# Dealing the positions of a group to partitions four in a row, in a fused four-layer graph network

**Profiler page.** One profiled execution on the slowest core, in us unless ns is written; L12 is line 12 of the kernel. 1 busy time (PEld: TensorE's weight loads), 2 busy tenths in 40 slices (PEclk: granted clock), 3 DMA queues, 4 the chain that ended last, 5 costly groups with the idle time before them and its releaser, 6 DMA issues. The chain is left out here.

```text
span 9400.2 us, 136648 instructions
## 1 busy us (share of the span) xinstructions
PE 7196.1 (77%) x25919; PEld 4159.1 (44%) x25919; DVE 6318.6 (67%) x17950; ACT 4521.3 (48%) x9416; POOL 5835.3 (62%) x6504
## 2 busy tenths in 40 slices
PE   4556557999989999999899999978877667753332
PEld 3445553444444444444566666643333334431111
DVE  5777772222244445666799999988888889975554
ACT  3666663444434444555444444447763347742222
POOL 5777777777744444444455555557766556657777
PEclk7666668999999999999776776769985779975555
DMA  3333434555545554555222222228865569963332
GB/s 82 96 96 101 102 97 123 145 147 147 145 142 151 152 153 139 152 153 153 72 59 61 59 61 59 62 71 216 212 174 136 135 168 253 253 174 102 101 102 81
DMA packets 1710442, 1195.09 MB, mean 127 GB/s; under 512 B 311023, under 2 KB 1535212, under 8 KB 1710316
## 3 DMA queue, kind: packets, MB, share of 16 engines
q1 hardware_dynamic: 1554780, 956.15, 35.7%
q0 software_dynamic: 150528, 236.27, 10.7%
q10 hardware_dynamic: 5008, 1.32, 0.1%
HBM read 737.93 MB, written 464.93 MB: 128 GB/s over the span
## 5 line engine op out<-in xcount | busy, mean ns | idle before, releaser
L1427 PE MATMUL bank<-ident,gcn_summed 128*128 128x128 f32 (+1 forms) x1568 | 329.6, 349 | 1102.9 <-DVE gcn_summed L1577 1102.8
L1051 POOL DMA_INDIRECT conv_src_rows<-t_h,conv_at_src x784 | 808.3, 1031 | 305.9 <-issue 190.0
L1394 POOL DMA_INDIRECT gcn_src_rows<-t_x,gcn_at_src x784 | 810.7, 1034 | 238.9 <-issue 191.5
L1527 ACT ACTIVATE gcn_y<-bank,gcn_b 64x512 f32<-64x512 f32 (+1 forms) x392 | 268.4, 685 | 1300.4 <-PE bank L1465 1300.4
L1427 PEld LDWEIGHTS bank<-ident,gcn_summed 128*128 128x128 f32 (+1 forms) x1568 | 204.9, 163 | 1424.4 <-issue 1172.7
L1188 ACT ACTIVATE conv_phi<-bank,phi_b 128x512 f32<-128x512 f32 x588 | 404.0, 687 | 654.7 <-PE bank L1126 654.7
L692 PE MATMUL bank<-wskip,node_x1T 128*128 128x128 f32 x784 | 303.8, 491 | 506.1 <-ACT node_x1T L722 506.1
L1244 DVE SCALAR_TENSOR_TENSOR conv_hT<-bank,proj_b,conv_convT 128x512 f32<-128x512 f32 x98 | 73.6, 751 | 846.3 <-ACT conv_convT L1202 846.3
L1125 PE MATMUL bank<-conv_srcT,w_src 128*128 128x512 f32 x1176 | 606.8, 598 | 5.2 <-ACT conv_srcT L1163 3.9
L1126 PE MATMUL bank<-conv_ownT,w_own 128*128 128x512 f32 x1176 | 603.9, 595 | 0.0
L1110 PE MATMUL bank<-conv_mean,psi_w 128*128 128x512 f32 x1176 | 555.1, 594 | 2.6 <-ACT conv_convT L1202 2.6
(11 more groups left out here) (317 smaller groups left out, 20379.5 us busy)
## 6 DMA issues: line engine op xcount, KB each, us to landing
conv_inv<-inv_count SPq DMA_DIRECT2D x294, 256.0 KB
t_h<-node_h_rows SPq DMA_DIRECT2D x196, 256.0 KB
t_x<-node_x_rows SPq DMA_DIRECT2D x196, 256.0 KB, 3.7
t_h<-conv_rows SPq DMA_DIRECT2D x196, 256.0 KB
gcn_own_rows<-t_x SPq DMA_DIRECT2D x196, 256.0 KB
gcn_n_rows<-t_x SPq DMA_DIRECT2D x196, 256.0 KB
gcn_res_rows<-t_x SPq DMA_DIRECT2D x196, 256.0 KB, 3.6
node_x_rows<-x SPq DMA_DIRECT2D x98, 256.0 KB
```

The lines of the kernel that those rows point to most:

```text
L1051: pool.indirect_dma_start(rows_[:, j * D:(j + 1) * D], None, table[:, :], bass.IndirectOffsetOnAxis(ap=index[:, j:j + 1], axis=0))\
L1394: pool.indirect_dma_start(src_rows[s][:, j * wide:(j + 1) * wide], None, table[:, :], bass.IndirectOffsetOnAxis(ap=at_src[u8][:, j:j + 1], ...
L1427: last = pe.transpose(b_agg[0:wide, j * P:(j + 1) * P], summed[s][:, j * wide:(j + 1) * wide], c.ident[:, :])
```

**Old kernel.**

- time, median of 3 runs: 9419.12 us (9405.14 to 9421.19)
- profiled execution's own time: 9401.96 us
- its span: 9400.2 us
- TensorE matmul, busy: 7196.1 us (77%), 25919 instructions
- TensorE weight load, busy: 4159.1 us (44%)
- VectorE, busy: 6318.6 us (67%)
- ScalarE, busy: 4521.3 us (48%)
- GpSimd, busy: 5835.3 us (62%)
- DMA packets: 1710442, of which 1535212 under 2 KB
- packets of the queue that loads and stores use: 1554780, 956.15 MB, 35.7% of 16 engines

**Task.**

```python
def _L0_gnn_ref(...):                     # three convolutions
    def conv(h, l):
        x_i, x_j = h[dst], h[src]
        m = mlp(jnp.concatenate([x_i, x_j - x_i], axis=1), phi_w1[l], phi_b1[l], phi_w2[l], phi_b2[l])
        agg = jax.ops.segment_sum(m, dst, num_segments=n) / deg
        return mlp(agg, psi_w1[l], psi_b1[l], psi_w2[l], psi_b2[l])
    h = relu(conv(x, 0)) + x @ proj_w + proj_b
    h = relu(conv(h, 1)) + h
    return conv(h, 2)

def _L1_gnn_ref(...):                     # attention, 4 heads of 32
    a = jnp.einsum('ehd,ehd->eh', q[src], k[dst]) / jnp.sqrt(jnp.float32(D))
    # softmax of a over the edges of one dst -> sa
    rst = jax.ops.segment_sum(sa[:, :, None] * v[src], dst, num_segments=n).reshape(n, HD)
    skip = feat @ Wskip + bskip
    g = jax.nn.sigmoid(jnp.concatenate([skip, rst, skip - rst], axis=-1) @ Wgate + bgate)
    # layernorm, gamma, beta, PReLU of g * skip + (1 - g) * rst

def _gcn_layer(h, W, b, ...):             # twice in L2 (128 -> 64 -> 64), twice in L3 (128 -> 128 -> 128)
    return segment_sum((h @ W)[src] * norm[:, None], dst) + b

x = _layernorm(x + _L0_gnn_ref(...)); x = _layernorm(x + _L1_gnn_ref(...))
x = _layernorm(x + _L2_gnn_ref(...)); x = _layernorm(x + _L3_gnn_ref(...))
```

**Modification.** Position 4*p + j of a group is now row j of partition p. The four rows of a partition follow one another in DRAM, so a group's load or store has runs of 2 KB where it had 512 bytes. The tiles with a column for each position keep their order. So a transpose from rows to columns writes every fourth column of its output in PSUM, and a transpose or matmul that takes such columns as its weights reads every fourth column of SBUF. The index and scale tiles with a value for each position are laid out by the same rule, on the host and in `edge_scalars`. Indirect transfers keep their number and their size.

```diff
 def group_rows(table, first_row, g):
-    return table[bass.ds(first_row + g * GROUP, GROUP), :].rearrange("(j p) f -> p j f", p=P)
+    return table[bass.ds(first_row + g * GROUP, GROUP), :].rearrange("(p j) f -> p j f", p=P)
...
-def transpose_tiles(pe, out, rows, c):
+def of_tile(j):
+    return slice(j, GROUP, TILES)
+
+def rows_to_columns(pe, out, rows, c):
     for j in range(TILES):
-        at = slice(j * P, (j + 1) * P)
-        last = pe.transpose(out[:, at], rows[:, at], c.ident[:, :])
+        last = pe.transpose(out[:, of_tile(j)], rows[:, j * P:(j + 1) * P], c.ident[:, :])
+    return last
+
+def columns_to_rows(pe, out, columns, c):
+    for j in range(TILES):
+        last = pe.transpose(out[:, j * P:(j + 1) * P], columns[:, of_tile(j)], c.ident[:, :])
     return last
...
 # node pass
-                        transpose_tiles(pe, bank[4], x1_rows[(u - 3) % 4], c).then_inc(S["x1_turned"], 1)
+                        rows_to_columns(pe, bank[4], x1_rows[(u - 3) % 4], c).then_inc(S["x1_turned"], 1)
...
-                            pe.matmul(bank[5][:, at], x1T[s][:, at], c.wskip[:, :], start=True, stop=True)
-                            last = pe.matmul(bank[6][:, j:j + 1], x1T[s][:, at], c.gate_own[:, :], start=True, stop=True)
+                            pe.matmul(bank[5][:, j * P:(j + 1) * P], x1T[s][:, of_tile(j)], c.wskip[:, :], start=True, stop=True)
+                            last = pe.matmul(bank[6][:, j:j + 1], x1T[s][:, of_tile(j)], c.gate_own[:, :], start=True, stop=True)
...
-                        transpose_tiles(pe, bank[2], h1T[s], c)
-                        transpose_tiles(pe, bank[3], h2T[s], c).then_inc(S["h_turned"], 1)
+                        columns_to_rows(pe, bank[2], h1T[s], c)
+                        columns_to_rows(pe, bank[3], h2T[s], c).then_inc(S["h_turned"], 1)
...
 # conv passes
-                            transpose_tiles(pe, b_own, own_rows[u], c)
-                        transpose_tiles(pe, b_src, src_rows[u], c).then_inc(S["turned"], 1)
+                            rows_to_columns(pe, b_own, own_rows[u], c)
+                        rows_to_columns(pe, b_src, src_rows[u], c).then_inc(S["turned"], 1)
...
-                        transpose_tiles(pe, b_rows, convT[(u - 3) % 2] if last_layer else hT[(u - 3) % 4], c)\
+                        columns_to_rows(pe, b_rows, convT[(u - 3) % 2] if last_layer else hT[(u - 3) % 4], c)\
...
 # gcn passes (the other transposes there likewise)
-                            last = pe.transpose(b_agg[0:wide, j * P:(j + 1) * P],
+                            last = pe.transpose(b_agg[0:wide, of_tile(j)],
                                                 summed[s][:, j * wide:(j + 1) * wide], c.ident[:, :])
...
                             last = pe.transpose(b_rows[:, j * row_wide:(j + 1) * row_wide],
-                                                y[s][0:row_wide, j * P:(j + 1) * P], c.ident[0:row_wide, 0:row_wide])
+                                                y[s][0:row_wide, of_tile(j)], c.ident[0:row_wide, 0:row_wide])
...
 # attention
-                        transpose_tiles(pe, b_own, own_rows[s], c)
-                        transpose_tiles(pe, b_src, src_rows[s], c).then_inc(S["turned"], 1)
+                        rows_to_columns(pe, b_own, own_rows[s], c)
+                        rows_to_columns(pe, b_src, src_rows[s], c).then_inc(S["turned"], 1)
...
-                            cols = slice(j * P, (j + 1) * P)
+                            cols = of_tile(j)
                             pe.matmul(heads[:, j, 0:4], den[s][:, cols], c.head_pick[:, :], start=True, stop=True)
                             pe.matmul(heads[:, j, 4:8], num[s][:, cols], c.gate_heads[:, :], start=True, stop=True)
                             last = pe.matmul(heads[:, j, 8:9], own[:, cols], c.gate_own[:, :], start=True, stop=True)
...
-                        transpose_tiles(pe, b_num, num[s], c).then_inc(S["num_turned"], 1)
+                        columns_to_rows(pe, b_num, num[s], c).then_inc(S["num_turned"], 1)
...
-                            pe.matmul(b_skip[:, cols], own[:, cols], c.wskip[:, :], start=True, stop=False)
+                            pe.matmul(b_skip[:, cols], own[:, of_tile(j)], c.wskip[:, :], start=True, stop=False)
...
-                        transpose_tiles(pe, b_x1, ownT[(u - 3) % 4], c).then_inc(S["own_back"], 1)
+                        columns_to_rows(pe, b_x1, ownT[(u - 3) % 4], c).then_inc(S["own_back"], 1)
...
 # host
     def in_tiles(line):
-        return line.reshape(COLS, P).T
+        return line.reshape(GROUPS, P, TILES).transpose(1, 0, 2).reshape(P, COLS)
```

More of the change, by code:

```diff
@@ L682, in step @@
                         wait_from(pe, S["xT"], g)
-                        transpose_tiles(pe, bank[0], x_rows[u], c).then_inc(S["x_turned"], 1)
+                        rows_to_columns(pe, bank[0], x_rows[u], c).then_inc(S["x_turned"], 1)
                     g = live(i, 3)
@@ L899, in edge_scalars @@
 def edge_scalars(nc, a, c, e, r, bank):
-    QUARTER = COLS // 4
     with ExitStack() as ctx:
@@ L906, in sb @@
             return ctx.enter_context(nc.sbuf_tensor(f"scal_{name}", shape, dt))
-        line = [sb(f"line{n}", [QUARTER, 4, P]) for n in range(2)]
+        line = [sb(f"line{n}", [GROUPS, GROUP]) for n in range(2)]
         own = [sb(f"own{n}", [P, COLS]) for n in range(2)]
@@ L915, in _ @@
                 for n, row in enumerate((r.dinv2, r.dinv3)):
-                    sp.dma_start(line[n][:, :, :], row.rearrange("(b t p) -> t b p", b=4, p=P)).then_inc(S["loaded"], 16)
+                    sp.dma_start(line[n][:, :], row.rearrange("(g f) -> g f", f=GROUP)).then_inc(S["loaded"], 16)
                 sp.dma_start(weight[:, :], a["weight_tiles"]).then_inc(S["loaded"], 16)
@@ L923, in _ @@
                 for n in range(2):
-                    for b in range(4):
-                        last = pe.transpose(bank[n][:, b * QUARTER:(b + 1) * QUARTER], line[n][:, b, :],
-                                            c.ident[0:QUARTER, 0:QUARTER])
+                    for j in range(TILES):
+                        last = pe.transpose(bank[n][:, j * GROUPS:(j + 1) * GROUPS], line[n][:, of_tile(j)],
+                                            c.ident[0:GROUPS, 0:GROUPS])
                 last.then_inc(S["turned"], 1)
@@ L943, in _ @@
                 for n in range(2):
-                    last = dve.tensor_copy(own[n][:, :], bank[n][:, 0:COLS])
+                    last = dve.tensor_copy(own[n][:, :].rearrange("p (g j) -> p g j", j=TILES),
+                                           bank[n][:, 0:COLS].rearrange("p (j g) -> p g j", j=TILES))
                 link(last)
@@ L1432, in step @@
                             for j in range(TILES):
-                                last = pe.transpose(b_own[0:wide, j * P:(j + 1) * P],
+                                last = pe.transpose(b_own[0:wide, of_tile(j)],
                                                     own_rows[u][:, j * wide:(j + 1) * wide], c.ident[:, :])
@@ L1438, in step @@
                             wait_alone(pe, S["passed"], S["n_xT"], g)
-                            transpose_tiles(pe, nb_x, n_rows[u], c).then_inc(S["n_turned"], 1)
+                            rows_to_columns(pe, nb_x, n_rows[u], c).then_inc(S["n_turned"], 1)
                     g = live(i, 2)
@@ L1453, in step @@
                                 last = pe.transpose(nb_y1[:, j * out_wide:(j + 1) * out_wide],
-                                                    n_y[s][0:out_wide, j * P:(j + 1) * P], c.ident[0:out_wide, 0:out_wide])
+                                                    n_y[s][0:out_wide, of_tile(j)], c.ident[0:out_wide, 0:out_wide])
                             last.then_inc(S["n_y1_turned"], 1)
@@ L1476, in step @@
                         wait_alone(pe, S["passed"], S["n_sum_rows"], g)
-                        transpose_tiles(pe, nb_sum, n_sum[s], c).then_inc(S["n_sum_turned"], 1)
+                        columns_to_rows(pe, nb_sum, n_sum[s], c).then_inc(S["n_sum_turned"], 1)
                 run_steps(pe, step, 4, 12, 4)
```

**Predicted.** It took TensorE to bound the conv passes and attention, and VectorE, not DMA, the busiest graph-convolution stretch. 9419 + 76 (strided loads) - 25 (longer runs) = 9470 us, range 9360 to 9800 us.

**Effect.** The edit cost 2.6% of the run time.

The changed kernel takes 9656.26 us (median, 9652.72 to 9668.02) against 9416.29 us of the kernel before beside it: a ratio of 1.0259, 95% interval 1.0241 to 1.0277, so 240 us slower. The transfers did change as meant.

The account below looks back on a forecast made before the run.

Parts of the forecast that it names:

- Transfers were not what the kernel waited for: Whole kernel: TensorE paces conv and attention; VectorE is busy 616.39 of 700 us in the heaviest-traffic graph-convolution stretch.
- 2 KB runs return little, 25 us: Graph-convolution passes: longer runs lower the DMA share and give back 25 us, a tenth of 245 us VectorE idle.
- with such traffic: Three graph-convolution passes, some 2050 us, taken to resemble the stretch with DMA share 0.86 and VectorE idle 84 of 700 us.
- Each of 52 strided weight loads in the conv and attention passes costs 15 ns, 76 us in all: Three conv passes and attention: 52 loads per group reading every fourth column, 52 x 98 x 15 ns = 76 us.
- a longer load shows at once under matmuls of 4 columns: Attention's head matmuls: loads take 196 ns under matmuls of 4 columns, so any lengthening shows at once.
- the sum: Whole kernel: 9419 us plus 76 us for strided loads minus 25 us for longer runs, giving 9470 us.
- A harsher form, each load twice as long, would add 719 us: Conv passes and attention: each strided load takes twice its 141 ns, 10113 us in all; chance one in ten.
- Strided writes cost nothing: Conv passes and attention: 24 transposes per group that write every fourth column were given no cost.
- The graph-convolution passes only gain: Graph-convolution passes: only a saving from longer runs, 25 us, entered the total; strided-load costs counted only conv passes and attention.

**Why the prediction named the right cause and mis-sized it.**

**The cause: strided weight loads, above all those of attention's head matmuls.** The change is 240 us slower because TensorE's weight loads that read every fourth column of float32 data take 1.5 to 1.7 times as long (141 to 207 ns and, in the head matmuls, 192 to 330 ns). With those loads alone set back to neighbouring columns, and the 2 KB transfers and strided writes kept, the kernel took 9388.47 us against 9394.38 us before (ratio 0.9994, 0.9985 to 1.0004). With the strided loads of the head matmuls alone put into the kernel before, it took 9585.39 us (ratio 1.0202, 1.0185 to 1.0219). The attention pass went from 1755.7 to 1949.1 us, the first graph-convolution pass from 688.8 to 744.2 us, and the other passes together changed by under 5 us.

**How it shows.** A group of the attention pass has 12 head matmuls, each made of two instructions: 24 matmul instructions with 1 or 4 columns, each behind a weight load of 128 columns. Before, from the timeline (start, us, instructions in the row):

```profile
5543.95 0.39 PE L1759 MATMUL bank<-head_pick,att_den 128*128 128x4 f32 x2 [0.93 <-DVE att_z L1948]
5544.19 0.36 PE L1760 MATMUL bank<-gate_heads,att_num 128*128 128x4 f32 x2
...
5546.43 0.40 PE L1761 MATMUL bank<-gate_own,att_ownT 128*128 128x1 f32 x2
```

After:

```profile
5553.64 0.52 PE L1769 MATMUL bank<-head_pick,att_den 128*128 128x4 f32 x2
5554.03 0.61 PE L1770 MATMUL bank<-gate_heads,att_num 128*128 128x4 f32 x2
...
5558.69 0.61 PE L1771 MATMUL bank<-gate_own,att_ownT 128*128 128x1 f32 x2
```

From 5544.19 to 5546.43 there are ten steps of two, 2.24 us, or 0.112 us for one load and its matmul; from 5554.03 to 5558.69 ten steps take 4.66 us, 0.233 us each. That is 0.121 us x 24 = 2.9 us for this group. TensorE had rested before, that is stood idle: the wait of 0.93 us for VectorE in the first line is such a rest, and it is gone after.

The timelines of the pass, from 4600 us to 6200 us before and to 6400 us after, give the mean of a group: 17.41 us before and 19.35 after. Its head matmuls take 2.82 and 5.52 us, TensorE's rests 0.95 and 0 us, all else 13.64 and 13.83 us. So the head matmuls add 2.70 us, the rests give 0.95 us of it back, and 0.19 us of other work, not traced further, complete the 1.94 us; 193.4/98 = 2.0 us is the loss of the pass by group.

**In attention it is not the clock.** The granted clock over an attention stretch fell only from 0.71 to 0.67. In the two groups above, the stretches that hold the head matmuls had 1.00 before and 0.92 after, near the 2.4 GHz level both times, and a fall to 0.92 does not double a step:

```profile
5544.00:5546.50 2.50, 2.50 (x23) 2.50 (x23) 2.50 (x3) 2.47 (x5) 2.18 (x2) 1.00 0.18 52
```

```profile
5553.60:5558.90 5.30, 5.30 (x25) 5.30 (x24) 5.05 (x16) 3.48 (x9) 2.47 (x3) 0.92 0.39 118
```

At a clock of 1.00 the loads of the last conv pass's transposes back to rows went from 141 to 207 ns as well. The middle one of the three durations is the median, before and then after:

```profile
L547 PEld LDWEIGHTS bank<-ident,conv_convT x392: 138/141/143, 3614.7 to 4523.1; 128*128 128x128 f32 x196
```

```profile
L558 PEld LDWEIGHTS bank<-ident,conv_convT x392: 195/207/218, 3615.8 to 4527.3; 128*128 128x128 f32 x196
```

**In the first graph-convolution pass it is the clock, and the loads brought it down.** There it fell from 0.94 to 0.97 in stretches inside the pass to 0.80 to 0.91, and it came back to 0.95 to 0.98 when that pass alone got its plain loads back (9589.16 us, the pass 687.0 us). The timeline of after shows two matmul instructions of the same line at either level, and the stretches around them the clock, 0.50 (the 1.2 GHz level) and 1.00:

```profile
6604.08 1.97 PE L1475 MATMUL bank<-gcn_agg,gcn_w 128*64 128x512 f32 x2
...
6620.60 1.07 PE L1475 MATMUL bank<-gcn_agg,gcn_w 128*64 128x512 f32 x2
```

```profile
6604.10:6607.70 3.60, 3.60 (x6) 0.74 (x5) 2.54 (x5) 1.36 (x2) 2.17 (x3) 0.50 0.83 196
6619.60:6622.40 2.80, 2.80 (x7) 0.65 (x6) 2.63 (x5) 2.16 (x5) 0.55 (x1) 1.00 0.45 141
```

Of the 97 distances between neighbouring groups of that pass, 9 before and 36 after contain matmuls slowed wholly or in part like the first row. They are 8.5 and 8.4 us long, the others 6.51 and 6.59 us. So 27 more slowed groups, some 2 us each, make about 54 us, nearly the whole loss of 55 us. At the full clock the longer loads cost 0.08 us of a group, as TensorE's rests in it gave way, from 1.19 to 0.73 us. Why the clock fell in more groups stays open; the traces show only that TensorE rested less there.

**The prediction, point by point.**

- *Transfers were not what the kernel waited for, so 2 KB runs return little, 25 us.* The first half was right: packets fell from 1554780 to 613392 and the DMA share of the third graph-convolution pass from 0.91 to 0.80, and no pass got measurably shorter. The 25 us were too much; 2 KB runs and strided writes together, without strided loads, gave a ratio of 0.9994, with 1 inside the interval. They were a tenth of what VectorE idles over three passes "with such traffic", and the second of the three had a DMA share of only 0.54 to 0.57 before.
- *Each of 52 strided weight loads in the conv and attention passes costs 15 ns, 76 us in all.* This is the step that failed. The term was too small, and its form was wrong: the price was spread evenly over all such loads. The 24 loads of attention's head matmuls lost 193 us, 82 ns each instead of 15 (in TensorE's steps, before its rests give way, 0.11 to 0.12 us). With those alone undone attention was 4.2 us from its old time, so its other 16 cost next to nothing; the 12 of the conv passes cost at most 3.8 us. They lengthen too (141 to 207 ns), but under matmuls of more columns most of it is hidden: four transposes of 128 columns in the last conv pass took 0.44 us before and 0.47 after. The prediction had seen that a longer load shows at once under matmuls of 4 columns, and did not carry it into the sum. That 9656 us lies between its bounds of 9360 and 9800 us is luck as far as the sum goes, which had 51 us of loss where 240 were measured.
- *A harsher form, each load twice as long, would add 719 us.* A step of a load and its small matmul did double, 0.112 to 0.233 us; the loads themselves grew 1.5 to 1.7 times. The count was wrong, for the same reason: only loads that nothing covers count, and TensorE's rest takes part of them up. The pass over plain nodes, which the sum left out, shows the second half: it has 24 strided loads a group, 8 of them under matmuls of 1 column, and the conv passes began at 1435.0 us instead of 1434.9. TensorE's busy time from 50 to 1435 us rose from 791 to 837 us, all of it out of its rests.
- *Strided writes cost nothing.* Right: transposes that write every fourth column of PSUM kept their 273 ns, and the kernel that keeps all such writes beside plain loads took no longer than before.
- *The graph-convolution passes only gain; the sum has no cost for their strided loads.* Missed: the first of them lost 55 us. Eight of its twelve transposes back to rows have 64 columns, too few to cover their loads: four of them took 0.36 us before and 0.59 after. TensorE went from 82 to 92 busy of 100 us, and the lower clock made most of the loss. The third pass has as many strided loads but 128 columns under each, a clock of 1.00 and VectorE at 183.58 of 200 us; it lost nothing.

That more columns cover a longer load is read from these steps and from where the time went; no run changed the number of columns alone.

**The distance between columns.** In the kernel before, with only the loads of the head matmuls changed, every second float32 column (8 bytes apart) gave loads of 196 ns and 9401.67 us in one run, beside 9397.05 us unchanged; every fourth (16 bytes apart) gave 330 ns and 9585.39 us. The Trainium skill, Advanced Engine Details and Errata, SBUF Cachelines, has a 16-byte line in SBUF and asks for at least two hits on a line to absorb the latency of an access. This case agrees at both distances. The Trainium skill, Advanced Engine Details and Errata, PSUM Cachelines, has any access pattern that is not contiguous slow matmuls significantly. Here it did not: 273 ns with neighbouring columns and with every fourth. So the measurement decides for these float32 transposes.

**What to carry to other kernels.**

A layout that makes transfers longer pays only in a pass that waits for transfers; look at which engine is full there, not at the DMA share. When it moves the stride into TensorE, put it on the side that writes PSUM, or keep weight reads within 8 bytes of each other, and search for the loads with few columns in the matmul behind them: those show the cost where TensorE has no rest left, and matmuls of 128 columns hid most of it here. Work out such a term by load, cover and rest, pass by pass, instead of an average over all loads, and look at the granted clock of the pass as well.

**What the runs showed of the hardware.**

- A weight load of 128 float32 columns whose columns lie 16 bytes apart takes 330 ns in a row of such loads, against 192 ns with neighbouring columns; a load and its small matmul take 0.233 us for 0.112 us. With 8 bytes between columns it is 196 ns.
- A transpose that writes float32 columns 16 bytes apart in PSUM takes the same 273 ns as one that writes neighbours.
- The granted clock can fall with slower loads although TensorE is busier: 0.95 with neighbouring columns and 0.80 with every fourth in one stretch of the first graph-convolution pass (0.95 to 0.98 and 0.80 to 0.91 over the pass), while its busy time was 82.29 and 91.81 of 100 us. Groups with matmuls slowed to half speed took 8.4 us there, the others 6.59 us; there were 36 and 61 of them, and 9 and 88 before.
